# A graph layer with a ternary feed-forward: a new order of the first unit, of the gate stage's loads and of the tail

### What is the reference?

```python
N, D, R, E = 1250, 1024, 8, 20000
xn = layernorm(x)
u = xn @ root + bias
for r in range(R):                       # edges of type r, mean over each target's edges
    u = u + segment_mean((xn[src])[type == r], dst) @ weight[r]
z = concatenate([u, xn]) @ w_gate + b_gate
x = x + tanh(u) * z + xn * (1 - z)
y = layernorm(x) * gamma + beta
x = x + fake_quant_int8(y) @ ternary(ffn_weight).T
```

### What does the change do?

Start: the identity is made by VectorE; TensorE runs products on a tile of zeros before the first transpose and behind it; tile 0 is loaded and normalised alone; the square root's table is loaded by an early call; low parts of the first unit's weights are split between VectorE (0, 1, 6, 7) and GpSimd (2 to 5); ScalarE evicts the transposes of tile 0 before weight parts 4 to 7. The rank products are placed between products. The accumulating transfer of agg_dram becomes ten, one per tile. Gate stage: the order of transposes, splits and tanh changes, buffers A and the gate's bias move, z of tile 0 has a buffer of its own, and loads are issued earlier or on other conditions; gamma and beta are loaded in unit 2. Tail: products whose result is not used stand behind the last two transposes, and tile 0 is quantised to bf16 in two halves.

```diff
-        A = [G[0], G[1]]
+        A = [EV, G[1]]
+        b_gate = G[0]
+        Zb = [G[1]] + [Zz[t % 2] for t in range(1, NT)]
-        TRANSPOSE_AT = {(0, 1): 1, (1, 5): 2, (2, 3): 3, ...
+        TRANSPOSE_AT = {(0, 6): 1, (1, 5): 2, (2, 5): 3, ...
+        RANK_AT = {(3, 6): 0, (3, 7): 1, **{(4 + (n - 2) // KT, (n - 2) % KT): n for n in range(2, NT)}}
-        LN_GROUPS = ((0, 2), (2, 5), (5, NT))
+        LN_GROUPS = ((0, 1), (1, 2), (2, 3), (3, 5), (5, 7), (7, NT))
 # SyncE
+            load_x(0)
+            for k in range(4):
+                load_first(k)
+            load_x(1)
+            for k in range(4, KT):
+                load_first(k)
...
 # SyncE, unit 19, row tile 8
+                                load_xd(0)
+                                sp.wait_ge(y_stored[0], 16 * (stored(19) // 2 + 1))
+                                load_z(0)
...
+                                for lo, hi, done_sem in ((6, whole, ur_out), (4, 6, ur_mid), (0, 4, ur_low)):
+                                    sp.dma_start(rz_dram[N + lo * TP:N + hi * TP, :]..., agg[:, lo:hi, :]).then_inc(done_sem, 16)
 # SyncE, gate stage
             for t in range(2, NT):
                 sp.wait_ge(xb_ready, t - 1)
                 load_xd(t)
-                if t + 1 < NT:
-                    sp.wait_ge(r_ready, t)
-                    load_u(t + 1)
                 sp.wait_ge(y2_ready, 2 * (t - 1))
-                load_z(t)
+                if t == 2:
+                    load_u(3)
+                else:
+                    load_z(t)
+                if t + 2 < NT:
+                    sp.wait_ge(tr_ready, 2 * NT + 2 * (t + 1))
+                    sp.wait_ge(th_done, t + 1)
+                    load_u(t + 2)
 # TensorE
+            pe.wait_ge(zeros_set, 1)
+            idle_products(22)
+            pe.wait_ge(ident_set, 1)
...
                                     transpose_tile(XA[0], 0, 0)
+                                    idle_products(5)
...
-            for t in (2, 3):
-                transpose_u(t)
-            for t, j in ((1, 0), (0, 1), (1, 1)):
-                gate(t, j)
+            transpose_u(2)
+            gate(1, 0)
+            transpose_u(3)
+            gate(0, 1)
+            gate(1, 1)
...
+            def keep_busy(count):
+                for _ in range(count):
+                    pe.matmul(tb[0][:, :], w_hi[:, 0, 0, 0:P], w_hi[:, 0, 1, :], start=True, stop=True)
+            transpose_n(NT - 2)
+            keep_busy(16)
+            transpose_n(NT - 1)
+            keep_busy(19)
 # ScalarE
-            for k in range(3):
+            act.wait_ge(warm_set, 1)
+            act.activation(gmx[:, :], gmx[:, :], ACT.Sqrt)
+            for k in range(2):
                 first_hi(k)
             sqrt_group(0)
-            for k in range(3, 6):
+            for k in range(2, 4):
                 first_hi(k)
             for h in range(2):
                 tr_half(h, 0, h)
-            for k in range(6, KT):
+            for k in range(4, KT):
                 first_hi(k)
+            sqrt_group(1)
...
             # gate stage
-            for k in range(STG):
+            for k in range(STG - 1):
                 w_split_hi(16 * (20 * 2 + k // STG + 1), 1, k)
+            tanh_u(0)
+            tanh_u(1)
...
 # VectorE
+            statistics(0)
             roots(0)
+            first_lo(0)
+            first_lo(1)
+            split_x(0)
+            statistics(1)
+            roots(1)
+            first_lo(6)
+            first_lo(7)
+            split_x(1)
...
 # GpSimd
-                        if (n, s, m) == (4, 1, 2):
...
-                            pool.dma_start(rz_dram[0:N, :], agg_dram[0:N, :], accum_op=ALU.add, max_dma_last_dim=4 * H
+                        if (n, s) == (4, 1) and m >= 2 or (n, s) == (5, 0) and m < 2:
+                            t = (m - 2) % NT
+                            pool.dma_start(rows(rz_dram, t), rows(agg_dram, t), accum_op=ALU.add, max_dma_last_dim=4 * H
                                            ).then_inc(u_summed, 16)
```

More of the change, by code:

```diff
@@ L125, in build @@
         s_const = sem("s_const")
+        zeros_set = sem("zeros_set")
+        zeros_used = sem("zeros_used")
+        warm_set = sem("warm_set")
+        ident_set = sem("ident_set")
+        first_lo_v = sem("first_lo_v")
+        first_lo_g = sem("first_lo_g")
         s_x = [sem(f"s_x{t}") for t in range(NT)]
@@ L177, in build @@
         ur_out = sem("ur_out")
+        ur_mid = sem("ur_mid")
+        ur_low = sem("ur_low")
         w_kept = sem("w_kept")
@@ L257, in build @@
         XA = T + G + [X0, X1]
-        TRANSPOSE_AT = {(0, 1): 1, (1, 5): 2, (2, 3): 3, (3, 3): 4, (4, 5): 5, (5, 1): 6, (5, 5): 7, (6, 1): 8, (6, 5): 9}
-        LN_GROUPS = ((0, 2), (2, 5), (5, NT))
-        first_stage = [w_stage[:, 2, :], w_stage[:, 3, :], evict[:, 0, :], evict[:, 1, :]] + [w_stage[:, k, :] for k in range(STG)]
+        TRANSPOSE_AT = {(0, 6): 1, (1, 5): 2, (2, 5): 3, (3, 3): 4, (4, 5): 5, (5, 1): 6, (5, 5): 7, (6, 1): 8, (6, 5): 9}
+        RANK_AT = {(3, 6): 0, (3, 7): 1, **{(4 + (n - 2) // KT, (n - 2) % KT): n for n in range(2, NT)}}
+        LN_GROUPS = ((0, 1), (1, 2), (2, 3), (3, 5), (5, 7), (7, NT))
+        first_stage = [w_stage[:, 2, :], w_stage[:, 3, :], evict[:, 0, :], evict[:, 1, :], w_stage[:, 0, :], w_stage[:, 1, :],
+                       X1[:, 0:H], X1[:, H:D]]
+        zeros = X0.bitcast(BF16)[:, 0:H]
         cntt, capt, base, delta_t, cap_i, tmp10 = (sm[:, 10 * i:10 * i + 10] for i in range(6))
@@ L356, in load_first, with load_u, load_xd, load_z @@
             def load_first(k):
-                if k >= 6:
-                    sp.wait_ge(w_lo_done, k - 5)
                 sp.dma_start(first_stage[k], wall[k * P:(k + 1) * P, :]).then_inc(w_first[k], 16)
-            for t in range(2):
-                load_x(t)
[L364 to L371, removed]
+            def load_u(t):
+                sp.dma_start(A[t % 2][0:nr(t), :].rearrange("p (u c) -> p u c", u=2), rz_v[t * TP:t * TP + nr(t), 0:2, :]
+                             ).then_inc(a_in[t % 2], 16)
+            def load_xd(t):
+                sp.dma_start(Xx[t % 2][0:nr(t), :], rows(x, t)).then_inc(x_in[t % 2], 16)
+            def load_z(t):
+                sp.dma_start(Zb[t][0:nr(t), :].rearrange("p (u c) -> p u c", u=2), rz_v[t * TP:t * TP + nr(t), 2:4, :]
+                             ).then_inc(z_in[t % 2], 16)
+            load_x(0)
[4 more added lines that the diff above has]
+                load_first(k)
+            for t in range(2, NT - 2):
+                load_x(t)
+            sp.wait_ge(first_lo_v, 4)
+            sp.wait_ge(first_lo_g, 4)
+            sp.wait_ge(zeros_used, 1)
+            for t in (NT - 2, NT - 1):
                 load_x(t)
+            sp.sem_inc(w_lo_done, KT)
             sp.wait_ge(s_const, 4)
@@ L387, in _ @@
                                              ).then_inc(w_landed[m % STG], 16)
+                            if (n, s, m) == (1, 0, 0):
+                                for a, v in enumerate((gamma, beta)):
+                                    sp.dma_start(ln_t[:, a, :], v.rearrange("(k p) -> p k", p=P), allow_slow_non_contiguous=True
+                                                 ).then_inc(s_bc, 16)
                             if n == 0 and s == 0 and m == 7:
@@ L396, in _ @@
                             if (n, s, m) == (5, 0, 4):
-                                sp.wait_ge(u_summed, 16)
+                                sp.wait_ge(u_summed, 16 * NT)
                                 sp.wait_ge(agg_set, NH)
@@ L415, in _ @@
                                              ).then_inc(tern_st[m % 2], 16)
[L417 to L429, removed]
             for k in range(STG, KT):
@@ L432, in _ @@
                 load_w(21 * KT + k, k)
-            sp.wait_ge(ur_out, 32)
-            sp.wait_ge(tr_ready, 2 * NT + 8)
-            load_z(0)
+            sp.wait_ge(ur_mid, 16)
+            load_z(1)
+            sp.wait_ge(ur_low, 16)
             sp.wait_ge(th_done, 2)
             load_xd(1)
-            load_z(1)
-            sp.wait_ge(r_ready, 1)
+            for q in range(2):
+                sp.wait_ge(y_stored[q], 8 * stored(20))
             load_u(2)
+            sp.wait_ge(tr_ready, 2 * NT + 8)
+            load_z(2)
             for t in range(2, NT):
@@ L443, in _ @@
                 load_xd(t)
-                if t + 1 < NT:
-                    sp.wait_ge(r_ready, t)
-                    load_u(t + 1)
                 sp.wait_ge(y2_ready, 2 * (t - 1))
-                load_z(t)
+                if t == 2:
[6 more added lines that the diff above has]
+                    load_u(t + 2)
             ternary = tern_dram.rearrange("(o p) c -> p o c", p=P)
-            sp.wait_ge(r_ready, NT)
+            sp.wait_ge(tr_ready, 2 * NT + 2 * NT)
+            sp.wait_ge(th_done, NT)
+            sp.wait_ge(base_step, NT)
```

(142 more changed lines are left out.)

10 lines of the change are left out of this document (3 added, 7 removed).

### What does the profiler show before the change?

One profiled execution on the slowest core, in us unless ns is written; L12 is line 12 of the kernel. 1 busy time (PEld: TensorE's weight loads), 2 busy tenths in 40 slices (PEclk: granted clock), 3 DMA queues, 4 the chain that ended last, 5 costly groups with the idle time before them and its releaser, 6 DMA issues.

```text
span 1537.6 us, 21452 instructions
## 1 busy us (share of the span) xinstructions
PE 1477.2 (96%) x6619; PEld 1164.9 (76%) x6619; DVE 865.8 (56%) x1684; ACT 559.5 (36%) x907; POOL 891.9 (58%) x806
## 2 busy tenths in 40 slices
PE   6999999999999999999999999999979999969978
PEld 5877877777777878778787787878757878758854
DVE  6467911331332556565255555538878888456876
ACT  3311222211211433343244343426534655345652
POOL 3224865787761777777277777436546666076620
PEclk9999999999999999999999999999999999989989
DMA  6343533333332555555355555567785778643313
GB/s 227 109 156 96 184 103 109 84 82 82 83 90 94 184 163 175 177 165 175 123 165 159 166 180 159 142 224 237 219 209 162 239 228 215 203 150 131 104 66 134
DMA packets 111431, 236.49 MB, mean 154 GB/s; under 512 B 25677, under 2 KB 27460, under 8 KB 111322
## 3 DMA queue, kind: packets, MB, share of 16 engines
q0 software_dynamic: 43552, 107.59, 26.0%
q1 hardware_dynamic: 67770, 127.59, 23.9%
HBM read 173.50 MB, written 63.98 MB: 154 GB/s over the span
## 4 chain that ended last, share of the span: by engine, by line
PE 88%; DVE 4%; DMA 3%; issue 2%; POOL 2%; ACT 1%; DVEq 0%; SPq 0%; POOLq 0%; ACTq 0%
PE yb L518 24%; PE yb L520 24%; PE yb L519 24%; PE ab L500 3%; PE ab L501 2%; PE yb L631 1%; DMA w_stage<-in_weights 1%; PE cnt_b L500 1%; PE perm_b L500 1%; PE perm_b L501 1%; PE cnt_b L501 1%; PE ab L631 1%; DMA gath<-y_dram,idx_all 1%; PE tb L471 1%; PE ab L518 1%
## 5 line engine op out<-in xcount | busy, mean ns | idle before, releaser
L518 PE MATMUL yb<-w_hi,xt_hi 128*128 128x512 f32 (+1 forms) x1680 | 668.5, 398 | 4.6 <-DVE agg L1144 2.4
L520 PE MATMUL yb<-w_hi,xt_lo 128*128 128x512 f32 (+1 forms) x1680 | 662.3, 394 | 0.0
L519 PE MATMUL yb<-w_lo,xt_hi 128*128 128x512 f32 (+1 forms) x1680 | 661.5, 394 | 0.0
L518 PEld LDWEIGHTS yb<-w_hi,xt_hi 128*128 128x128 f32 (+1 forms) x1680 | 312.9, 186 | 79.1 <-DVE xt_lo L344 3.4
L520 PEld LDWEIGHTS yb<-w_hi,xt_lo 128*128 128x128 f32 (+1 forms) x1680 | 312.3, 186 | 77.6
L519 PEld LDWEIGHTS yb<-w_lo,xt_hi 128*128 128x128 f32 (+1 forms) x1680 | 313.0, 186 | 75.0
L661 ACT ACTIVATE evict<-yb 128x512 f32<-128x512 f32 (+1 forms) x190 | 113.1, 595 | 666.5 <-PE yb L520 666.5
L1255 POOL DMA_INDIRECT gath<-y_dram,idx_all x264 | 262.0, 992 | 144.7 <-DVE msg_lo L1015 64.2
L1278 POOL DMA_INDIRECT tab_dram<-extra x160 | 206.4, 1290 | 55.8 <-issue 55.8
L1252 POOL DMA_INDIRECT w_slot<-inv_dram,idx_all x176 | 174.3, 990 | 95.1 <-DVE idx_all L1018 42.8
L1015 DVE SCALAR_TENSOR_TENSOR msg_lo<-gath,w_slot,msg_hi 128x512 fp32r<-128x512 f32 x132 | 99.0, 750 | 141.0 <-ACT msg_hi L713 140.5
(11 more groups left out here) (244 smaller groups left out, 1466.8 us busy)
## 6 DMA issues: line engine op xcount, KB each, us to landing
w_stage<-in_weights SPq DMA_DIRECT2D x174, 256.0 KB, 3.4
y_dram<-evict SPq DMA_DIRECT2D x144, 256.0 KB
agg<-in_ffn_weight POOLq DMA_DIRECT2D x16, 512.0 KB, 4.3
rz_dram<-evict SPq DMA_DIRECT2D x27, 256.0 KB
agg<-in_x SPq DMA_DIRECT2D x9, 512.0 KB, 4.3
agg<-rz_dram SPq DMA_DIRECT2D x9, 512.0 KB, 3.5
gath<-y_dram,idx_all POOLq DMA_INDIRECT x264, 3.8
gath<-in_x SPq DMA_DIRECT2D x8, 512.0 KB, 4.5
```

What stands on the lines that cost most here:

```text
L518: pe.matmul(o, xh, w_hi[:, s, k, :], start=k == 0, stop=False)
L519: pe.matmul(o, xh, w_lo[:, s, k, :], start=False, stop=False)
L520: return pe.matmul(o, xl, w_hi[:, s, k, :], start=False, stop=k == KT - 1)
```

### What were the times without the change?

| | |
|---|---|
| median of 3 runs | 1541.35 us (1541.29 to 1548.33) |
| the profiled execution: its own time, its span | 1539.31 us, 1537.6 us |
| TensorE busy, mean granted clock | 1477.2 us (96%), 0.986 |
| VectorE, ScalarE, GpSimd busy | 56%, 36%, 58% |
| first product of unit 0; first tile of unit 0 evicted | at 16.07 us; at 27.21 us |
| granted clock from 1110 to 1138 us (mean) | 0.91 |
| granted clock from 1373 to 1385 us (TensorE idle) | 0.60 |
| sixteen products of the last stage, second group on | 3.45 us |

### Did it help?

Change in run time: -2.5%.

The changed kernel takes 1506.03 us (median of 4 runs, 1504.40 to 1507.00) against 1542.88 us (4 runs, 1541.29 to 1548.33): a ratio of 0.9754, with a 95% interval of 0.9727 to 0.9781.

The account below looks back on a forecast made before the run. TensorE, busy for 96% of the span, was taken to bound the kernel. Start 5.5, rank products 1, unit 17 8, gate stage 18 and tail 4 us sum to 36.5 us won, giving 1505 us, between 1495 and 1520.

Parts of the forecast that it names:

- the start: Kernel start: first product near 12 us instead of 16.1, first tile ending near 21 us, not 27.2; 5.5 us won.
- the rank products: Rank products placed between other products instead of in a row: 1 us won.
- unit 17: Gathers pass between ten small transfers: 6.7 us of TensorE idling plus about 1.5 us at half clock, so 8 won.
- the gate stage: Idles of 3.7, 2.4 and 12.6 us: first goes, others shrink, 2.5 us stay, 2 us of clock added; 18 won.
- the tail: First sixteen products took 6.5 us, later ones 3.45; fillers keep the clock, first quantised tile in halves: 4 us won.
- ten transfers that each delay a pair of gathers: Slower case: transfers queued with gathers on GpSimd; with early loads 40 us lost in the last two loops, 1545; slower 0.02.
- early loads at the end of a stage that hold up weights: Slower case's other half: early stage-end loads delay weights; with the ten transfers 40 us lost, 1545; slower 0.02.

### Why the prediction came out right, and which of its terms were off

The prediction was 1505 us, from a sum of 36.5 us of TensorE's stops and lower clock removed; 1506.03 us was measured. The main cause is the one it named: TensorE, busy for 96% of the span before, stood still or ran at its lower clock in five places, and the change fills them. Followed from event to event through the two profiled executions, the start gave 4.0 us, the rank products 4.5, unit 17 8.0, the gate stage 14.0 and the tail 4.4, less 2.2 us lost on the way: 32.7 us of span (1537.6 to 1504.9). The mean granted clock rose from 0.986 to 0.998.

That the total came within about 1 us is in part luck. Term by term the sum was 3.9 us too small in two places (rank products, tail) and 7.7 us too large in the others (start, gate stage, and what was lost on the way), so it was 3.8 us above the 32.7 us that the traces hold. The distance does not show because the timed runs of the kernel before, from which the prediction subtracted (median 1541.35 us), lay 2.0 us above its profiled execution (1539.31 us), and the changed kernel's profiled execution (1506.61 us) 0.6 us above its median.

- **One large accumulating transfer ahead of the gathers in unit 17: 8 us predicted, 8.0 measured.** With the transfer made one again, and nothing else changed, this unit's stretch is 9.3 us longer, and TensorE stops for 7.1 us behind a gather that took 16.9 us to land. The Trainium skill, "DMA: Bandwidth & Descriptors", section "Two DMAs through the same engine are not ordered", says that descriptors of one queue on one DMA engine start in order; the trace agrees as far as it goes, with the gather issued 2 us after the large transfer and landing within 0.2 us of it.

- **The tail, filler products and a first tile in halves: 4 us predicted, 4.4 measured.** Without the filler products at both ends of the kernel, 2.7 us of the tail come back. So most of it is the clock, and the tile quantised in halves has at most the rest, 1.7 us.

- **The start: 5.5 us predicted, 4.0 measured.** The first product came at 11.13 us instead of 16.07; about 12 was forecast. The size went by the first eviction, at 27.21 us before, as if it were the end of the first tile's products (and 27.2 less the forecast 21 is 6.2, of which 5.5 were counted without a reason given); it stood behind ScalarE's root for a later group (27.10 us). The first eviction came 8.2 us earlier, but the last product of that tile ended only 5.8 us earlier, at 18.9 us instead of 24.7. At the second eviction 4.7 us were left, because TensorE then waited 0.9 us for the low part of tile 1, and in unit 1 4.0. The fillers hold 1.8 us of the gain: without them the first products take 0.43 us from start to start, with them 0.23. The Trainium skill, "TensorE: Matmul & The Clock Gate", Part 1, says that this clock has two levels, 1.2 and 2.4 GHz; the trace agrees with its two paces, 0.43 and 0.23 us.

- **The rank products: 1 us predicted, 4.5 measured.** This term was read from TensorE's idle time alone. Put back in a row they show 1.0 us of idle, and yet the tile takes 3.2 us longer: ten small products are drawn out over 4.6 us at the pace of VectorE's copies, and 3.5 us of that count as busy. The rest is the clock, which was 0.81 around the row before and stayed at 1.00 with the row put back in the changed kernel.

- **The gate stage: 18 us predicted, 14.0 measured; here a step failed.** The prediction added three stops of TensorE, 3.7, 2.4 and 12.6 us, as if each were lost for itself. It let the first go because a gate product now stands between two transposes, left 2.5 us of the others standing, and added 2 us for the lower clock. Measured, 5.5 us stand, and the stage gained 0.8 us beyond the 13.2 us of stops removed. The reason is that the last stop is ended by a chain beside TensorE: a weight load, weight splits and tile 0's sum on VectorE, norm and tanh on ScalarE, the load of u. With the new order of its own work TensorE reaches that point earlier and waits longer, in one stop of 4.8 us, after which the clock falls (0.83 over the next 15.5 us) and costs 2.55 us. With TensorE's old order put back and all else kept, the stops are 2.8 and 1.1 us, the clock stays at 1.00, and from unit 19's last eviction to the transposes of tile 5 it takes 46.7 us instead of 50.7 (48.9 to 50.5 in three kernels that leave this stage alone). So the earlier loads made the larger part of this stage's gain, and the new order of TensorE took 2 to 4 us of it back. With x and z of tile 0 loaded late again, the stage is 6.8 us longer up to the transposes of tile 4; with the load of u waiting for GpSimd's subtraction again and not for tanh alone, 2.8 us. If these two add, they leave some 5 of the 14.7 us won up to that point to the rest of the stage's new order (tanh ahead of the last weight splits, the order of splits, the gate's bias); that rest was not tried by itself.

- **Not forecast: the second turn of the loop over the relation weights, -1.6 us.** At the turn into unit 12 TensorE shows two waits named "issue", 1.2 us together, that the trace before has not. It is no cost of one edit: in six kernels that differ elsewhere the same stretch took 5.68 to 8.00 us, against 5.83 before and 7.43 after. What sets it stays open.

The prediction also named what could have made the kernel slower by 40 us: ten transfers that each delay a pair of gathers, and early loads at the end of a stage that hold up weights. The first did not come: each transfer took GpSimd about 1.0 us to issue, and TensorE's longest wait for gathered rows was 0.8 us. The second came, though small. The weight load at the head of the chain above took 9.3 us from issue to landing, and ScalarE converted that part 11.9 us after unit 19's last eviction (10.8 to 11.4 us in five other kernels with the early loads), against 8.0 us before and 7.0 us with x and z of tile 0 loaded late. So the early loads pay for part of their gain themselves.

### What carries over to other kernels?

Stops of the bounding engine don't add when a chain on other engines ends the last of them: find what ends the last stop, shorten that chain first, and only then reorder the engine itself. Several short stops can be better than one long one, because the long one can also cost the clock behind it (2.55 us here); filler products are a cheap remedy where a stop can't be removed (2.7 us in the tail). Idle time is not all of a stall: small products that go at the pace of their consumer look busy, so compare the time from one event to the next and not the waits alone.

### What did the runs show of the hardware?

With TensorE's old order in the gate stage, a stop of 2.8 us left the granted clock up (four transposes behind it in 0.66 us, 0.60 without a stop). Behind the 3.7 us stop of the kernel before, four transposes took 1.11 us, and stops of 4.6 to 12.6 us were followed by the lower clock for a few microseconds; the work from the transposes of tile 4 to those of tile 5 then took 14.3 to 15.8 us in seven kernels, where it took 12.9 at a clock of 1.00. The length of one stop does not tell it all: the ten rank products in a row, with 1.0 us of gaps, stood in a stretch at 0.81 in the kernel before (104 to 112 us) and at 1.00 in the changed kernel with the row put back (100 to 108 us).

One VectorE sum of 128x1024 takes 1.27 to 1.28 us in eight of its ten executions, each begun in a gap of GpSimd's work, and 3.44 and 3.41 us in the two that begin while GpSimd works through its own sums; the 3.44 us stand in the chain that ends the 4.8 us stop. The timeline of VectorE in the changed kernel:

```profile
1338.79 3.44 DVE L1212 SCALAR_TENSOR_TENSOR gath<-gath,sm 128x1024 f32<-128x1024 f32 x1
...
1348.96 3.41 DVE L1212 SCALAR_TENSOR_TENSOR agg<-agg,sm 128x1024 f32<-128x1024 f32 x1 [0.45 <-POOL agg L1431]
...
1359.06 1.28 DVE L1212 SCALAR_TENSOR_TENSOR agg<-gath,sm,agg 128x1024 f32<-128x1024 f32 x1 [0.40 <-POOL agg L1431]
```

and that of GpSimd in the same kernel. Each long sum starts within 0.1 us of a GpSimd operation of 2.4 us and ends 1.1 us after that operation's end (1342.23 behind 1341.14, 1352.37 behind 1351.28), as if it ran only then; the short one falls into a gap of GpSimd:

```profile
1338.74 2.40 POOL L1423 TENSOR_TENSOR agg<-agg,gath 128x1024 f32<-128x1024 f32 x1 [2.24 <-DMA agg<-rz_dram]
1341.13 2.17 POOL L1426 TENSOR_SCALAR extra<-agg,mv,amax 128x1024 f32<-128x1024 f32 x1
...
1348.89 2.39 POOL L1423 TENSOR_TENSOR agg<-agg,gath 128x1024 f32<-128x1024 f32 x1
1352.33 1.20 POOL L1426 TENSOR_SCALAR extra<-gath,mv,amax 128x1024 f32<-128x1024 f32 x1 [1.04 <-ACT agg L792]
...
1356.34 2.68 POOL L1431 TENSOR_TENSOR agg<-agg 128x1024 f32<-128x1024 f32 x1
1360.48 2.40 POOL L1423 TENSOR_TENSOR agg<-agg,gath 128x1024 f32<-128x1024 f32 x1 [1.46 <-DMA agg<-rz_dram]
```

The Trainium skill, "SBUF — State Buffer", section "Who interferes with whom", has VectorE and GpSimd share one pair of ports under an exclusive lock; the trace agrees with 1.28 against 3.44 us, and with an end that follows GpSimd's.
